# Attention on one core: a value round behind both score launches of the odd piece instead of between them

### Which function is being tuned?

```python
attn = jnp.einsum('bhqd,bhkd->bhqk', q, k) / jnp.sqrt(jnp.float32(d))
causal = jnp.triu(jnp.ones((s, s), dtype=bool), k=1)
attn = jnp.where(causal[None, None], -jnp.inf, attn)
attn = attn + rpb[rel_idx].transpose(2, 0, 1)[None]
w = jax.nn.softmax(attn, axis=-1)
o = jnp.einsum('bhqk,bhkd->bhqd', w, v)
```

### Which lines change?

The condition under which a value round is issued asks for the second batch of the odd piece instead of the first. For `x` = 1 and 3, TensorE's order was: score of batch 0, search, value round, score of batch 1, search. It becomes: score of batch 0, search, score of batch 1, search, value round. All other engines keep their programs.

```diff
                             if p + 1 < PAIRS:
                                 search(p + 1, SLOTS * step + x, 1 - b)
-                            if b == 0 and x in (1, 3) and p >= 0:
+                            if b == 1 and x in (1, 3) and p >= 0:
                                 if step > 0 and p < PAIRS:
                                     sums(p, step - 1, x // 2)
                                 if step == 0 and p > 0:
                                     sums(p - 1, STEPS - 1, x // 2)
```

### Where does the old version spend its time?

The page is one execution under the profiler, slowest core; times in us unless marked ns, Lnnn a source line. Parts: engine busy times, 40 slices in busy tenths (PEclk is TensorE's granted clock), DMA queues, the critical chain, the costliest instruction groups (busy, mean ns, idle before and its releaser), DMA issues. The chain is left out here.

```text
span 2527.0 us, 42210 instructions
## 1 busy us (share of the span) xinstructions
PE 2378.5 (94%) x14291; PEld 1515.8 (60%) x14291; DVE 1927.7 (76%) x4358; ACT 1433.8 (57%) x2608; POOL 1045.6 (41%) x1030
## 2 busy tenths in 40 slices
PE   8999999999999999889999997999999999999992
PEld 4433333333333333467777775788888877787782
DVE  3878888888888884266666665999999999898366
ACT  3466666666666666444445454666566686654420
POOL 3511211111111111110000000999999887898464
PEclk9999999999999999999999998999999999999996
DMA  8643433333334421100000000111111122124795
GB/s 252 178 75 73 83 68 61 61 61 61 61 61 73 72 67 69 57 17 17 17 17 17 18 26 23 58 55 59 63 53 61 65 101 84 63 71 141 222 328 159
DMA packets 117326, 200.22 MB, mean 79 GB/s; under 512 B 16644, under 2 KB 75064, under 8 KB 113912
## 3 DMA queue, kind: packets, MB, share of 16 engines
q1 hardware_dynamic: 89880, 160.28, 24.3%
q10 hardware_dynamic: 21088, 20.45, 2.4%
q0 software_dynamic: 6144, 16.79, 2.0%
HBM read 114.18 MB, written 78.79 MB: 76 GB/s over the span
## 5 line engine op out<-in xcount | busy, mean ns | idle before, releaser
L619 ACT ACTIVATE ssm_in_dt<-att_s 128x512 f32<-128x512 f32 (+3 forms) x1280 | 609.7, 535 | 302.2 <-PE att_s L519 177.3
L519 PE MATMUL att_s<-att_qs,att_ks 49*128 49x512 f32 (+3 forms) x1280 | 428.3, 417 | 22.7 <-ACT ssm_in_dt L619 20.2
L519 PEld LDWEIGHTS att_s<-att_qs,att_ks 49*128 49x128 f32 x1280 | 207.2, 185 | 391.1 <-ACT ssm_in_dt L619 322.6
L506 PE MATMUL att_s<-att_ks,att_qs 49*128 49x512 f32 (+3 forms) x1280 | 426.4, 418 | 4.8 <-DVE att_qs L698 4.8
L1932 PE MATMUL ssm_ps<-ssm_hi,ssm_halves 128*128 128x512 f32 x1024 | 406.7, 397 | 14.3 <-DVE ssm_lo L2390 7.1
L1934 PE MATMUL ssm_ps<-ssm_hi,ssm_halves 128*128 128x512 f32 x1024 | 400.8, 391 | 0.0
L1933 PE MATMUL ssm_ps<-ssm_lo,ssm_halves 128*128 128x512 f32 x1024 | 400.7, 391 | 0.0
L430 POOL TENSOR_SCALAR_AFFINE_SELECT ssm_in_dt<-ssm_in_dt 128x256 f32<-128x256 f32 x256 | 104.1, 407 | 674.7 <-ACT ssm_in_dt L619 592.4
L2323 POOL TENSOR_TENSOR ssm_cc<-ssm_cc,ssm_h 128x512 f32<-128x512 f32 x256 | 332.2, 1298 | 74.3 <-DVE ssm_h L2419 65.3
L562 PE MATMUL att_o_ps<-ssm_in_dt,att_vst 128*32 128x512 f32 (+3 forms) x2560 | 341.0, 542 | 5.3 <-ACT ssm_in_dt L619 5.3
L2332 POOL TENSOR_TENSOR ssm_out_z<-ssm_out_z,ssm_cc 128x512 f32<-128x512 f32 x256 | 338.5, 1322 | 0.1
(11 more groups left out here) (331 smaller groups left out, 3686.7 us busy)
## 6 DMA issues: line engine op xcount, KB each, us to landing
qk_halves<-ssm_in_dt SPq DMA_DIRECT2D x64, 256.0 KB, 3.1
scan_halves<-ssm_halves SPq DMA_DIRECT2D x32, 512.0 KB, 2.9
ssm_halves<-scan_halves SPq DMA_DIRECT2D x32, 512.0 KB, 3.4
moe_sorted<-att_hidden SPq DMA_DIRECT2D x31, 512.0 KB, 10.1
moe_answers<-ssm_cc ACTq DMA_DIRECT2D x62, 256.0 KB, 4.0
att_far<-bias_tables SPq DMA_DIRECT2D x96, 136.0 KB, 8.5
att_stage_q<-qk_halves SPq DMA_DIRECT2D x96, 128.0 KB, 4.5
att_stage_k<-qk_halves SPq DMA_DIRECT2D x96, 128.0 KB, 5.9
```

The source lines that it names most:

```text
L506: mm = nc.tensor.matmul(s1[:, S1_BANK[at], 0:hi - lo], qs[p % 3][half(b, ROWS), I * P:(I + 1) * P], ks[p % 3][half(b, ROWS), lo:hi], start ...
L519: mm = nc.tensor.matmul(s2[:, turn % RING, 0:hi - lo], ks[p % 3][half(b, ROWS), J * P:(J + 1) * P], qs[p % 3][half(b, ROWS), lo:hi], start ...
L619: nc.scalar.activation(prob[:, b, step % 2, x * CH + lo:(x + 1) * CH], s2[:, turn % RING, 0:CH - lo], ACT.Exp, scale=1.0 / HD).then_inc(s2 ...
```

### What were the times without the change?

| | |
|---|---|
| time, median of 3 executions | 2527.65 us (2526.44 to 2528.9) |
| profiled execution, its own time | 2528.74 us |
| its span in the trace | 2527.0 us |
| TensorE matmuls busy | 2378.5 us, 94% |
| VectorE busy | 1927.7 us, 76% |
| ScalarE busy | 1433.8 us, 57% |
| scores (L519), 1280 matmuls | 428.3 us busy, 22.7 us idle before |
| searches (L506), 1280 matmuls | 426.4 us busy, 4.8 us idle before |
| value rounds (L562), 2560 matmuls | 341.0 us busy, 5.3 us idle before |
| exponentials (L619), 1280 | 609.7 us busy, mean 535 ns, 302.2 us idle before |

### What did the forecast say?

The prediction took TensorE, busy 193.01 of 200 us, and the three score banks as the bounds. Far-block half-steps +67 us and saved switches -8 us made about +58 us, 2586 us; it forecast 2585 us, range 2542 to 2612.

### Did it help?

Change in run time: +4.2%.

| | before | after |
|---|---|---|
| time, median | 2527.78 us (2526.16 to 2528.9) | 2632.35 us (2629.87 to 2636.4) |
| ratio to before, 95% interval | | 1.0417 (1.0405 to 1.0428) |
| span of the profiled execution | 2527.0 us | 2628.3 us |

The forecast was 2585 us, with a range of 2542 to 2612. The direction was right, the size was not.

What follows compares the result with a forecast made beforehand.

Steps and rivals of the forecast that it cites:

- The place: Half-steps whose even piece has a far bias: twelve of a head's twenty carry the cost; the other eight do not change.
- The net cost of such a half-step: Half-steps with a far block: later value round less give-back, +0.35 us each; 192 of them make 67 us.
- The delay of the value round: Odd piece behind a far block: second pair waits some 0.45 us for its bank; round starts 0.65 to 0.7 us later.
- The give-back behind the round: Between value round and next far block: two pairs instead of three, which took 0.89 us; gives back about 0.3 us.
- The saved mode switches: Output transposes directly behind the value round, twice a head: one switch less, perhaps 0.2 to 0.3 us each, -8 us.
- The rival: TensorE already paced by VectorE's or ScalarE's backlog: shorter wait, some 12 us won, 2515 us; faster by over 0.2% given 0.07.

### Why was the prediction right in direction and too small?

**What set the measured outcome.** The change made the kernel 104.6 us slower, because TensorE waits for a score bank. A half-step is what lies between one value round and the next, an even and an odd piece for both batches; a head has twenty. In twelve of them a far block, 12 small far-bias matmuls, stands behind the even piece. The launch of the odd piece's second batch reuses the bank of the even piece's first batch, whose exponential can start only behind the far block. Before, the value round of 1.06 us stood ahead of that launch and covered the exponential; now the launch stands ahead of the round and TensorE is idle. In the half-step read in both traces, the time from the odd piece's first launch to the value round grew from 0.43 to 1.18 us. With the searches (the scores for the next head's row maxima, which VectorE reads) left out of 15 heads, the move cost 80.9 us on three score banks (2486.6 to 2567.6 us) and nothing on four (2410.3 and 2405.9 us).

**The place was right.** The prediction put the cost into the twelve half-steps with a far block, and none into the other eight. The starts of the value rounds give +6.52 us a head for the twelve and -0.11 for the eight. With the round moved behind both launches only in the eight, the kernel took 2532.1 us beside 2529.1.

**The net cost of such a half-step was mis-sized: this is the step that failed.** The prediction took it as the later start of the value round less what the shorter burst of launches behind it gives back. It was put at +0.35 us and measured +0.54 on average, so the 192 of them made 104.3 us instead of 67. Three parts:

- The delay of the value round was put at 0.65 to 0.7 us; in the half-step read it was 0.75. The second launch came at 777.74, 0.65 us behind the start of the first exponential at 777.09. The prediction allowed about 0.55 to 0.6. The distance of exponentials in a row (1.58 us for three) was read for the time in which one frees its bank; this one is recorded with 0.60 us, and the launch follows 0.05 us behind its end.
- The give-back behind the round was put at 0.3 us and measured 0.23. Three pairs of a score and a search had taken 0.89 us, and a third of that was booked for one pair less; but the two that are left still take 779.83 - 779.16 = 0.67 us, so one pair less saved 0.22.
- One half-step stood for twelve. Others wait longer: in a narrower one, from the timeline of the kernel after, the second launch comes 744.19 - 743.38 = 0.81 us behind the first, since the exponential starts 0.16 us behind the first launch and not 0.10.

```profile
743.38 0.44 PE L519 MATMUL att_s<-att_qs,att_ks 49*128 49x384 f32 x1
...
743.54 1.47 ACT L619 ACTIVATE ssm_in_dt<-att_s 128x512 f32<-128x512 f32 x3 [1.58 <-PE att_s L535]
...
744.19 0.18 PEld L519 LDWEIGHTS att_s<-att_qs,att_ks 49*128 49x128 f32 x1 [0.63 <-ACT ssm_in_dt L619]
```

A net of two terms of opposite sign carries both errors in full: 0.08 more wait and 0.07 less give-back are small beside 0.7, and large beside 0.35.

**The saved mode switches came, but smaller than booked.** Twice a head the output transposes follow the value round directly now, and 8 us were booked for one change of TensorE's tiling mode less each time. The Trainium skill, "TensorEngine Tiling (Array Packing)", Tiling Modes, says that changing the tiling mode drains TensorE. The weight loads of the kernel after do stand idle 0.41 us with no releaser behind a far block, where the mode changes. The order does have one change less: score, round, score, transposes, score has become scores, round, transposes, score. One of the two sets of transposes lies in a half-step with a far block whose pieces are as wide as those of the next half-step. Before, these two took 3.94 and 3.09 us, and now they take 4.27 and 3.61, so the transposes add 0.66 us where they added 0.85: 16 x 0.19 = 3 us. This saving is already inside the +6.52 us a head. The other set stands between pieces of different widths, where a moved launch changes the distances by itself, and what it saved is not shown.

**The rival was rightly given little.** It held that VectorE's or ScalarE's backlog already paced TensorE, so that the wait would be shorter than read, and gave 2515 us. The wait was longer than read, and without the searches and VectorE's part in 15 heads the move still cost 80.9 us.

The Trainium skill, "Perfetto Trace Analysis", Optimization Strategy, reads the same gap repeating on the engine that should be saturated as a possible sign of too few buffers. These runs agree: with the searches left out, a fourth score bank removed the gap, and took 76.3 us (2486.6 to 2410.3) out of the order with the round between as well.

### What carries over to other kernels?

When work is moved between two launches of a ring, list for each launch whose read frees its buffer and what that read waits for. A block that needs no buffer of the ring, like a value round here, belongs ahead of the launch whose buffer is freed last. Price the move with the latency of one read from its start to the launch it releases, not with the pace of reads in a row, and check the net on more than one instance when it is the small difference of two terms.

### What did the runs show that was not expected?

With the searches left out, the three score banks held back the original order as well: a fourth took 76.3 us off it (2486.6 to 2410.3), although its idle time ahead of the scores was only 38.8 us on the page. Part of the 76.3 us is TensorE's clock, granted at 0.96 on average from 200 to 900 us on three banks and at 0.98 on four; in heads at full clock throughout, the fourth bank took a head from 53.14 to 53.42 us down to 49.39 to 49.95. Whether a fourth bank helps with the searches in was not tried.

Idle time "before" a group understates such a wait. TensorE's busy time rose by 50.5 us (2378.5 to 2429.0) with the change, for the same instructions: a score that stands by itself is recorded busy for 0.49 us, while in a burst the next one starts 0.23 to 0.34 us behind it and the overlap is counted once. The distance between starts of one recurring instruction showed all of it.
